# A three-layer cross network on one core: partitions counted (field, row group) in place of (row group, field)

### What is the reference?

```python
e = jnp.stack([tbl_f[ids[:, f]] for f in range(39)], axis=1)      # (1024, 39, 16)
x0 = xk = e
for idx, (W, b) in enumerate([(w0, b0), (w1, b1), (w2, b2)]):
    z = relu(jnp.einsum('bhd,bkd,hks->bsd', x0, xk, W) + b[None, :, None])   # s: 128
    if idx != 2:
        xk = z[:, :64, :]                 # the layer's first half goes on
        direct.append(z[:, 64:, :])       # the other half goes to the sum
    else:
        direct.append(z)
z = jnp.sum(jnp.concatenate(direct, axis=1), axis=-1)             # (1024, 256)
h = jnp.concatenate([z, dense_ctx], axis=1)
y = relu(relu(h @ W_top1 + b_top1) @ W_top2 + b_top2) @ W_top3    # (1024, 1)
```

### Which lines change?

The partition of layers 2 and 3 is counted 16 r + c in place of 8 c + r. The source of each x0 slice and of each spread lists its two outer dimensions in the other order, and the weights are laid out to match on the host, ahead of the launch. Sizes, numbers of transfers, their order of issue and all compute instructions stay as they are.

```diff
@@ spread_x0
-                    src = bass.AP(x0_dram, (t * SAVED_ROWS + i) * COLS, [[0, C], [NI * COLS, R], [1, COLS]])
+                    src = bass.AP(x0_dram, (t * SAVED_ROWS + i) * COLS, [[NI * COLS, R], [0, C], [1, COLS]])
                     sp.dma_start(x0_spread[:, t % 2, i, :], src).then_inc(slice_landed[t % 2][i], 16)
@@ spread_x1
-                src = bass.AP(x1_dram, t * HALF * COLS, [[NJ * COLS, C], [0, R], [1, NJ * COLS]])
+                src = bass.AP(x1_dram, t * HALF * COLS, [[0, R], [NJ * COLS, C], [1, NJ * COLS]])
                 sp.dma_start(x1_spread[:].rearrange("p j n -> p (j n)"), src).then_inc(x1_landed, 16)
@@ spread_x2
-                src = bass.AP(x2_dram, t * HALF * COLS, [[NJ * COLS, C], [0, R], [1, NJ * COLS]])
+                src = bass.AP(x2_dram, t * HALF * COLS, [[0, R], [NJ * COLS, C], [1, NJ * COLS]])
                 dst = x1_spread if last else x2_spread
                 sp.dma_start(dst[:].rearrange("p j n -> p (j n)"), src).then_inc(x2_landed, 16)
@@ spread_weights
-        return padded.reshape(R, NI, C, NJ, SIZE).transpose(2, 0, 1, 3, 4).reshape(P, NI, NJ, SIZE)
+        return padded.reshape(R, NI, C, NJ, SIZE).transpose(0, 2, 1, 3, 4).reshape(P, NI, NJ, SIZE)
```

### What does the profiler show before the change?

How to read it: one execution, slowest core, us unless ns; L and a number is a source line. 1 busy time by engine, 2 the same in 40 slices (tenths; PEclk the granted TensorE clock), 3 DMA queues, 4 the chain that set the end, 5 groups by cost and what they waited for, 6 DMA issues and landing times.

```text
span 1231.9 us, 13425 instructions
## 1 busy us (share of the span) xinstructions
PE 1166.4 (95%) x4160; PEld 782.8 (64%) x4160; DVE 1137.2 (92%) x815; ACT 832.5 (68%) x963; POOL 1041.2 (85%) x483
## 2 busy tenths in 40 slices
PE   0479999999999999999999999999999999999988
PEld 0145666666666666766666666766666666676765
DVE  2269999999999999999999999999999999999985
ACT  1146776677777776767776776777677777767753
POOL 6668999999999998889999999889999999756763
PEclk9879999999999999999999999999999999999999
DMA  7778888777877887677788877878887787775410
GB/s 223 169 170 195 177 190 183 179 175 171 172 173 178 186 174 169 147 181 171 169 195 172 181 164 165 179 165 177 182 182 172 164 187 176 168 159 139 120 39 1
DMA packets 137118, 204.52 MB, mean 166 GB/s; under 512 B 77426, under 2 KB 83238, under 8 KB 124502
## 3 DMA queue, kind: packets, MB, share of 16 engines
q1 hardware_dynamic: 120334, 188.74, 69.0%
q10 hardware_dynamic: 6472, 12.27, 3.5%
q0 software_dynamic: 10240, 2.64, 1.9%
HBM read 191.33 MB, written 12.26 MB: 165 GB/s over the span
## 4 chain that ended last, share of the span: by engine, by line
PE 64%; DVE 19%; issue 9%; DMA 4%; ACT 2%; POOL 1%; SPq 0%; DVEq 0%; ACTq 0%; POOLq 0%
PE z L461 21%; DVE prod L714 8%; PE z L473 8%; PE z L488 8%; PE z L475 8%; DVE half_lo L738 6%; PE z L510 5%; PE z L500 5%; PE z L498 5%; DVE half_prod L724 4%; DMA x_spread<-x_dram 2%; DMA x_dram<-x 1%; PE z L533 1%; PE z L544 1%; POOL gathered L407 1%
## 5 line engine op out<-in xcount | busy, mean ns | idle before, releaser
L418 POOL TENSOR_TENSOR lo<-prod,hi 128x2048 fp32r<-128x2048 f32 x159 | 734.3, 4618 | 91.8 <-ACT hi L922 68.9
L714 DVE TENSOR_TENSOR prod<-x_slice,x_spread 128x2048 f32<-128x2048 f32 x224 | 510.6, 2280 | 17.3 <-DMA x_spread<-x_dram 10.3
L461 PE MATMUL z<-prod,w_sb 128*128 128x512 f32 x896 | 413.1, 602 | 47.0 <-DVE prod L714 47.0
L407 POOL DMA_INDIRECT gathered<-table,idx x320 | 306.8, 959 | 81.5 <-issue 68.0
L922 ACT CAST hi<-prod 128x2048 fp32r<-128x2048 f32 x160 | 304.9, 1906 | 70.5 <-DVE prod L714 68.5
L461 PEld LDWEIGHTS z<-prod,w_sb 128*128 128x128 f32 x896 | 172.5, 193 | 217.9 <-issue 206.6
L934 ACT CAST half_hi<-half_prod 128x1024 fp32r<-128x1024 f32 x192 | 194.8, 1015 | 168.8 <-DVE half_prod L724 153.7
L473 PE MATMUL z<-hi,w_lo 128*128 128x512 f32 x640 | 258.0, 403 | 12.9 <-ACT hi L922 12.9
L475 PE MATMUL z<-hi,w_hi 128*128 128x512 f32 x640 | 254.6, 398 | 0.0
L738 DVE TENSOR_TENSOR half_lo<-half_prod,half_hi 128x1024 fp32r<-128x1024 f32 x192 | 233.6, 1217 | 19.1 <-ACT half_hi L934 19.0
L724 DVE TENSOR_TENSOR half_prod<-x_slice,x_spread 128x1024 f32<-128x1024 f32 x192 | 235.6, 1227 | 3.4
(11 more groups left out here) (55 smaller groups left out, 458.5 us busy)
## 6 DMA issues: line engine op xcount, KB each, us to landing
x_spread<-x_dram SPq DMA_DIRECT2D x64, 1024.0 KB
x_spread<-x_dram SPq DMA_DIRECT2D x160, 256.0 KB, 5.8
x_rot<-x_dram SPq DMA_DIRECT2D x32, 768.0 KB
x_rot<-x_dram SPq DMA_DIRECT2D x32, 384.0 KB
x_dram<-x ACTq DMA_DIRECT2D x64, 128.0 KB, 3.7
x_left<-x_dram SPq DMA_DIRECT2D x96, 80.0 KB
x_right<-x_dram SPq DMA_DIRECT2D x96, 80.0 KB
x_left<-x_dram SPq DMA_DIRECT2D x32, 192.0 KB
```

What stands on the lines that cost most here:

```text
L407: pool.indirect_dma_start(gathered[:, slot, k, :], None, table, bass.IndirectOffsetOnAxis(idx[:, t * FETCHES + k:t * FETCHES + k + 1], 0)) ...
L418: nc.gpsimd.tensor_tensor(lo[:, slot], prod[:, PROD_SLOT[at]], hi[:, slot], ALU.subtract).then_inc(lo_made[layer, g], 1)
L461: mm = nc.tensor.matmul(z[layer][:], w, prod[0:rows, slot, k, :], start=(start and k == 0), stop=(stop and c == chunks[-1]))
L714: nc.vector.tensor_tensor(prod[0:ROWS0 if layer == 0 else P, slot, 0:len(chunks), :], left, right, ALU.mult).then_inc(made[layer, g], 1)
```

### How fast was the old version?

| what | value |
|---|---|
| median of three runs | 1236.86 us |
| profiled execution, its time / its span | 1233.7 us / 1231.9 us |
| PE busy | 1166.4 us (95%) |
| DVE / ACT / POOL busy | 1137.2 / 832.5 / 1041.2 us |
| chain that ended last: PE, DVE, DMA | 64%, 19%, 4% |
| moved by DMA | 204.52 MB, mean 166 GB/s |
| of it on SyncE's queue | 188.74 MB in 120334 packets, 69.0% of 16 engines |

### What did the forecast say?

TensorE was taken to bound the kernel from 100 to 1150 us; 9.82 + 4.55 = 14.4 us of filling lay open, moving 1.4 us either way (2.3 with the store). Forecast 1236.0 us, 8 in 10 between 1229.5 and 1242.0.

### Did it help?

Slower: a run takes 13.9% more time than it did.

The changed kernel takes 1408.72 us (median of four runs, 1405.39 to 1410.86) against 1236.05 us of the kernel before on the same chip: 172.7 us more, a ratio of 1.1395 with a 95% interval of 1.1381 to 1.1408. The profiled execution's span is 1403.6 us. Instructions and their order on every engine are the same, and so is the work: VectorE is busy 1142.5 us (1137.2 before), ScalarE 833.7 (832.5).

What follows compares the result with a forecast made beforehand.

Steps and rivals of the forecast that it cites:

- it only alters which DRAM addresses stand next to each other: Slices and spreads: no instruction or byte added, so only the length of their transfers can act on the time.
- The order of addresses: Repeated reads come close together for slices, far apart for spreads; the two may move against each other, size unknown.
- 10% shorter or longer: Transfers in the pipeline's filling: assumed change, moving the time about 1.4 us either way, 2.3 us with the store.
- hides its share behind TensorE: Steady part, 100 to 1150 us: TensorE sets the time and nobody waits for transfers, so no cost shows.
- The filling: Start of the pipeline: store 8.56 us, spreads 9.82 and 4.55 us; 14.4 us directly open to the new order.
- The prediction's own way to a slower time: Filling: engines reading the same spread rows collide, adding 7.2 us, 1244 us in all; slower by over 0.2%: chance 0.20.
- the 4.55 us of a later spread: Filling: a later spread's time in the chain, added to the first spread's 9.82 us to give 14.4 us.

### Why was the prediction wrong?

**The main cause.** The change took the outermost size of the sources from 16 to 8, and with it the number of DMA engines that share one transfer. Eight closing packets per transfer are gone (1792 over 224 transfers), and a spread's landing is counted eight times in place of 16. The spread of layer 3 lands 16.4 us after its issue in place of 7.1, that of layer 2 12.0 us in place of 7.3 (medians of the steady part). Each then lands after VectorE is ready for it, step after step. Cutting the transfers of the kernel before so that 8 is outermost, with the old order of addresses, takes 1386.44 us against 1235.41: 151 us, where the change cost 172.7. The 1024 KB spreads carry it (141 us with them alone so cut); the 256 KB slices cost 2.4 us.

The Trainium skill says this outright: by the page "DMA: Bandwidth & Descriptors", section "Rules for kernel authors", an outermost dimension below 16, such as a leading zero-stride broadcast, keeps the whole transfer on at most that many engines. The traces agree, with 8 packets fewer per transfer.

**What held.** By its trace TensorE bounded the kernel before (busy 1166.4 of 1231.9 us), instructions and bytes are unchanged, and the time moved only through the transfers' length.

**First step that failed: "it only alters which DRAM addresses stand next to each other".** That took the access pattern for a list of addresses. It is also what the transfer is divided by, and the diff showed the number: 16 ahead of 8 became 8 ahead of 16. The order of addresses, which the prediction weighed with care, isn't needed for 151 of the 172.7 us; only the 22 us that the halved transfers leave can be its share.

**Second step that failed: transfers "10% shorter or longer", with a steady part that "hides its share behind TensorE".** The 10% came from no row, and the transfers became 2.3 and 1.6 times as long. That no engine waits for a transfer says that it is in time, not by how much. A spread that is used "one step after it is issued" in the order of the program is used about 11 or 12 us later in time, a third of a step. Before, layer 3's spread landed 4.8 us ahead of its first product and layer 2's 3.7 us (medians): room enough for 10%, but not for 9.2 and 4.7 us more. With the change each product begins 0.08 us after its spread has landed. In one step of the changed kernel VectorE was ready 11.0 us after the issue and waited 5.41 us more. In the mean a step went from 35.7 to 40.9 us. The excess repeats in each step, since layer 3's product is followed by those whose sums make the input of the next spread: wait, products, store, spread, wait. With only layer 3's spread cut so that 8 is outermost the kernel took 1331.93 us, with only layer 2's 1272.30 us.

**The filling.** The prediction's own way to a slower time, DMA engines that get in each other's way on the same DRAM rows, made a spread half as long again and charged 7.2 us to the filling of the pipeline alone, 1244 us in all. The filling did pay about as priced: its first spread went from 9.82 to 13.56 us, and layer 3's first spread was issued at 102.66 us in place of 94.27, 8.4 us later. But the cause was another, and 158 us came in the steady steps. One term of that sum was misread: the 4.55 us of a later spread is only a piece of it in the chain; it landed 7.26 us after its issue.

**What stays open.** The 22 us between halved transfers and the change; why layer 3's spread takes 16.4 us on eight engines where layer 2's, of the same size, takes 12.0 (it is issued right behind three slices, but with the slices on 16 engines it still took 15.3); and how the loss divides in the changed kernel with each spread put back on 16 engines as eight transfers of 128 KB, which takes 1304.13 us. There issuing a spread takes 3 us longer and the packets are slower; neither was isolated.

### What carries over to other kernels?

When a diff permutes the dimensions of a transfer, look at which size comes to stand outermost, before thinking of addresses: keep 16 there, as the kernel before did, and put the dimension of 8 inside. Before calling a transfer hidden, read the time from its issue to its first use and set the time to its landing against it: here 12.25 against 7.13 us for layer 3's spread, a room that 10% would not have used up and half the engines did. A low mean over 16 DMA engines is no proof of room: here the mean fell from 69.0% to 56.6% on SyncE's queue while the kernel came to wait for transfers on eight of them. Most of that fall comes from the longer span alone, over which 850 us of packets would be 60.6%.

### What else the runs showed of the hardware

The 16 engines' summed packet time on SyncE's queue fell with the change, from 69.0% of 1231.9 us to 56.6% of 1403.6 us (850 to 794 us), for the same 188.74 MB. With the transfers halved in the old order, and as many packets as before (120334), it is 788 us. So packets took a little less time in sum, and still the spreads took 1.6 and 2.3 times as long to land: halving the engines of a transfer cost far more than that gave back.

A transfer on all 16 engines isn't enough either. With each spread as eight transfers of 16 partitions the packets took 983 us, against 803 us with one transfer of 128 partitions (slices on eight engines in both; the order of addresses differs). The Trainium skill's page "SBUF — State Buffer", section "Door 1: The DMA port swizzle", says that DMA bandwidth depends on how many of the memory's 16 ports the partitions of a transfer reach, and by its rule 16 neighbouring partitions, counted from a multiple of 16, reach four. The slower packets fit that; no run varied the partitions alone.

With slices on eight engines the profile no longer gave them a landing time (5.8 us before, none after). For the 1024 KB spreads it gave none in either kernel, and it put most of VectorE's waits for a spread under "issue" also where the spreads ran on 16 engines as eight transfers (77.9 us). A nameless wait that is new, regular and in front of a tile's first reader is worth following to the transfer that fills the tile.
